# Node pass of a graph network: GRU differences kept in PSUM, four row buffers instead of two, and the first gathers of the next stage moved to the end of the pass

## The chip, the cores and the metric

The kernel runs on one core of one Trainium2 chip. The metric is device time in microseconds (us) of one launch, the median of the runs shown. A profiled execution has a span, from its first to its last instruction, and its own time, which is slightly longer.

## The reference

The network has four pre-normalised layers on 100,000 nodes with 64 features and 50,000 edges; each adds its result to `x`. Only the first two matter here.

```python
h = relu(layernorm(x));  x = x + segment_sum(h[src] * edge_weight[:, None], dst)      # layer 0
h = relu(layernorm(x))                                                                # layer 1, 4 steps:
#   a    = segment_sum(transformed[etypes, src], dst)       (transformed = h @ W[k] + b[k])
#   r, z = sigmoid(...), sigmoid(...) of a and feat;  n = tanh(i_n + r * h_n)
#   feat = (1 - z) * n + z * feat                           (computed as (feat - n) * z + n)
x = x + feat
```

Two more layers follow (typed messages, attention over the edges of a destination). The edges are sorted by `dst`; the `src` of an edge is random, so its row has to be gathered.

## The kernel before

A node that no edge ends at has `a = 0` in all four steps, so its four GRU updates need only its own row. The kernel uses that. `nodes_and_sum` (L517) does it for all nodes in one pass; nodes with incoming edges get a slot of their own behind the node rows of each table, and `graph_round` (L1253) runs the four steps for these slots, gathering the rows of the sources from the table of that step.

`nodes_and_sum` has two parts. First `norm` normalises the nodes (49 pairs of 1024-row groups) and writes the table `f0_rows` (`m.tab[0]`) and `h_and_label` (`m.ht`: the row, a label and a sign). Then `loop_nodes` (L494) runs `body(j)` for j from 0 to 51 on every engine, each a software-pipelined turn of 8 slots that does one pair's four GRU updates on two stages (FIRST, SECOND), with x added and the second norm begun. In the turns j = 24 (`TURN`) to 49 (`SUMMED` - 1) each body also does two chunks of 1024 edges of layer 0's sum ("summing"): TensorE turns the weighted rows, VectorE scans them along the sorted edges, and the result is normalised into the slots. j = 50 and 51 drain the pipeline.

One GRU update on VectorE is four instructions: `argument` (L1094, reads `p_n` in PSUM), `subtract` (L1104: `dif` = f - cand), `multiply` (L1111: `dif` = `dif` * zg) and `finish` (L1120: fT = `dif` + cand). `dif`, f, cand and zg lie in SBUF. The PSUM banks `p_s[0]` and `p_s[1]` are used by the edge sum only.

GpSimd (POOL) issues all indirect DMAs, in program order (L757): x rows of 25 chunks by destination (`gather_x`), then 392 label moves (L798, each writes 128 slot numbers over the labels of `h_and_label`), which have to be complete before any source row is gathered, and then for each of 49 chunks: confirm earlier stores (`stored_x`, which raises `s_moved`), some `gather_x`, `gather_h` of the chunk's source rows into `g[c % 2]` (eight indirect DMAs of 128 rows; it waits until ScalarE has taken chunk c - 2), and `store_x` of the x rows gathered in the same turn. ScalarE's `weigh` (L1017) waits for `gather_h(c)`, multiplies the rows by the edge weight and copies labels and signs out; chunk 0 is weighed in slot 6 of j = 23, so ScalarE waits there for the label moves and the first gather. SyncE's queue issues the ordinary loads and stores in the order of L702; `load_sum` waits for `s_moved`.

At the end of a stage all engines meet at a barrier (`release`, L100). `graph_round` then starts with `gather_rows` (L437), again eight indirect DMAs per chunk through a ring of four buffers; TensorE's first instruction of a chunk (L1347) waits for the chunk's rows.

Of the kernel before, what the change touches and what calls it, by code (L numbers as in the profile page):

```python
# [133 lines left out]
def allocate(nc, ctx, ins, out):  # L134
# [47 lines left out]
    m.alpha = dram("alpha", [1, EP])  # L182
    return m
# [253 lines left out]
def gather_rows(nc, pool, table, idx, g, s_read, s_g):  # L437

    for c in range(C):
        if c >= RING:  # L440
            for s, per_chunk in s_read:
                pool.wait_ge(s, per_chunk * (c - RING + 1))
        for j in range(8):
            nc.gpsimd.indirect_dma_start(  # L444
                out=g[:, c % RING, j, :], out_offset=None, in_=table,
                in_offset=bass.IndirectOffsetOnAxis(ap=idx[:, 8 * c + j:8 * c + j + 1], axis=0)).then_inc(s_g[c % RING], 16)
# [61 lines left out]

FIRST, SECOND = range(2)
# [7 lines left out]
def nodes_and_sum(nc, m):  # L517

    GR = 16
    with ExitStack() as ctx:  # L520
# [23 lines left out]
        g = sb("g", [P, 2, 8, HW])  # L544
# [7 lines left out]
        fs0 = sb("fs0", [P, 2, 8, D])  # L552
        fs0T = sb("fs0T", [P, 2, L])
# [45 lines left out]
        s_g = [sem(f"gathered{b}") for b in range(2)]  # L599
# [157 lines left out]
        def _(pool):  # L757
# [17 lines left out]
            def gather_h(c):  # L775
                if c >= 2:
                    pool.wait_ge(s_lb, 2 * (c - 1))
                for j in range(8):
                    nc.gpsimd.indirect_dma_start(  # L779
                        out=g[:, c % 2, j, :], out_offset=None, in_=m.ht,  # L780
                        in_offset=bass.IndirectOffsetOnAxis(ap=m.src_i[:, 8 * c + j:8 * c + j + 1], axis=0)).then_inc(s_g[c % 2], 16)
# [21 lines left out]
            begun, stored = X_EARLY, X_EARLY  # L803
            for c in range(C):
                due = min(C, max(c + 4, X_EARLY + (c + 1) * (C - X_EARLY) // C))
                for k in range(stored, begun):
                    stored_x(k)
                stored = begun
                for k in range(begun, due):
                    gather_x(k)  # L810
                gather_h(c)
                for k in range(begun, due):
                    store_x(k)
                begun = due
# [144 lines left out]
        def _(act):  # L959
# [57 lines left out]
            def weigh(c, b):  # L1017
                if live(c, C):
                    act.wait_ge(s_g[b], landed(c, b, 8))
                    if not is_below(c, 2):  # L1020
                        act.wait_ge(s_t, c - 1)
                    for k in range(8):
                        ins_ = nc.scalar.activation(w[:, b, k], g[:, b, k, 0:D], ACT.Copy, scale=m.ew_t[:, bass.ds(8 * c + k, 1)])
                    ins_.then_inc(s_w, 1)
                    nc.scalar.copy(m.lab_i[:, bass.ds(8 * c, 8)], g[:, b, :, D]).then_inc(s_lb, 1)
                    nc.scalar.copy(m.sgn_t[:, bass.ds(8 * c, 8)], g[:, b, :, D + 1]).then_inc(s_lb, 1)
# [8 lines left out]
            def body(j, summing):  # L1035
                one, two = j - 1, j - 2
                for q in range(8):
# [15 lines left out]
                    if summing and q == 2:  # L1053
                        weigh(window(j, 1), 1)
                    if q == 6 and (summing or is_last(j, TURN)):
                        weigh(window(j, 2), 0)

            loop_pairs(act, norm)
            loop_nodes(act, body)

        @block.vector
        def _(dve):
# [34 lines left out]
            def subtract(i, stage, t, u):  # L1097
# [6 lines left out]
                nc.vector.tensor_tensor(dif[:, stage, u], f, cand[:, stage, u], ALU.subtract).then_inc(s_chg[stage], 1)  # L1104

            def multiply(i, stage, t, u):
                n = 4 * i + 2 * t + u
                d = dif[:, stage, u]
# [4 lines left out]
            def finish(i, stage, t, u):  # L1113
# [6 lines left out]
                nc.vector.tensor_tensor(fT[:, stage, u, t, :], dif[:, stage, u], cand[:, stage, u], ALU.add).then_inc(s_f[stage], 1)  # L1120
# [80 lines left out]
            def body(j, summing):  # L1201
                one, two, n2 = j - 1, j - 2, j - 3
                for q in range(8):
                    b = q // 4
                    before = window(j, b - 1)
# [10 lines left out]
                    if live(at, NI):  # L1216
                        subtract(at, *last)
# [8 lines left out]
                    if live(i, NI):  # L1226
                        finish(i, *done)
# [8 lines left out]
                    if live(at, NI):  # L1236
                        multiply(at, *last)
# [15 lines left out]
def graph_round(nc, m, step):  # L1253

    last = step == 3
    with ExitStack() as ctx:
        a = Names(nc, ctx, f"step{step}")
        sb, ps, sem = a.sb, a.ps, a.sem
        g = sb("g", [P, RING, 8, D])
# [18 lines left out]
        s_g = [sem(f"gathered{q}") for q in range(RING)]  # L1278
# [55 lines left out]
        def _(pool):  # L1334
            gather_rows(nc, pool, m.tab[step], m.lab_i, g, [(s_t, 1)], s_g)
# [799 lines left out]
```

## Time and profile before

| | us |
|---|---|
| median of 3 runs | 5949.03 |
| lowest, highest | 5932.62, 5961.59 |
| profiled execution, its own time | 5957.04 |
| its span | 5955.3 |
| mean granted TensorE clock | 0.875 of 2.4 GHz |

Busy shares of the span: TensorE (PE) 68%, VectorE (DVE) 67%, ScalarE (ACT) 45%, GpSimd (POOL) 71%. They are averages over stages that differ, so the text reads stage by stage. By the start times of the instructions, the norm part and the loads end at about 357 us, bodies without the edge sum run to about 955 us, a hole follows to 1058 us, the bodies with the sum and the drain end at 2131 us, and the four graph steps run to about 4323 us. A row of the view of groups gives a group's count, busy time, the mean ns of one instruction, and the idle time of the engine ahead of them with what ended it; a row of the timeline gives start, duration, engine and line, and in brackets the idle time before it.

### The profile page before, as it was taken

To read this page: it belongs to the slowest core of one execution; us is meant where nothing else is said; L and a number is where in the kernel's file an instruction comes from. 1 tells how busy PE (TensorE), PEld (TensorE's weight loads), DVE (VectorE), ACT (ScalarE), POOL (GpSimd) and SP (SyncE) were. 2 spreads that over 40 slices of the span, in tenths; PEclk is the share of its full clock that TensorE was granted. 3 is DMA by queue.
4 is the path that set the end of the run, shared out by engine and by line. 5 is a ranking of instruction groups with operands and counts; after the bars stand their busy time and mean duration, and the time that the engine had idled before them with its cause. 6 is when DMAs were issued, how large, how long until landed. Compare 5 with 4: busy or idle time off the path is not lost. (4 is left out here: it accounts for less than half of the span.)

```text
span 5955.3 us, 70478 instructions
## 1 busy us (share of the span) xinstructions
PE 4060.6 (68%) x13097; PEld 2035.1 (34%) x13097; DVE 4017.7 (67%) x6524; ACT 2675.7 (45%) x4759; POOL 4213.3 (71%) x3993
## 2 busy tenths in 40 slices
PE   0059994788887879988997999899978861113221
PEld 0024452444444434433443444344434430001110
DVE  7779993788888767766776777577745555555331
ACT  2357772666665645545554555455433321220000
POOL 6768887666666257767776777677577757774777
PEclk9999997899998889999999999899989985555555
DMA  7854442565665444444443444455456642223331
GB/s 230 287 179 166 153 161 76 169 195 185 191 198 182 155 122 132 133 121 115 133 132 106 132 132 132 117 154 147 138 131 156 155 121 79 79 79 106 101 104 57
DMA packets 717709, 840.02 MB, mean 141 GB/s; under 512 B 167744, under 2 KB 367877, under 8 KB 717593
## 3 DMA queue, kind: packets, MB, share of 16 engines
q1 hardware_dynamic: 585657, 712.02, 37.0%
q0 software_dynamic: 129872, 125.48, 10.9%
q10 hardware_dynamic: 2064, 1.32, 0.1%
q14 instruction: 86, 0.70, 0.0%
q8 instruction: 30, 0.49, 0.0%
HBM read 429.74 MB, written 412.51 MB: 141 GB/s over the span
## 5 line engine op out<-in xcount | busy, mean ns | idle before, releaser
L444 POOL DMA_INDIRECT step_g<-f_rows,lab_i x1568 | 1576.7, 1006 | 700.4 <-issue 476.6
L798 POOL DMA_INDIRECT h_and_label<-slot,lab_at x392 | 564.6, 1440 | 140.1 <-issue 122.6
L1487 DVE COPY_PREDICATED step_p_m<-step_mask,step_wb 128x512 f32<-128x512 uint8 x588 | 413.0, 702 | 328.2 <-ACT step_wb L1434 276.4
L1395 PE MATMUL step_p_w<-step_gT,wT 128*128 128x512 f32 x1176 | 609.1, 600 | 6.2 <-ACT step_wb L1434 6.2
L779 POOL DMA_INDIRECT nd_g<-h_and_label,src_i x392 | 434.3, 1108 | 232.7 <-issue 112.8
L771 POOL DMA_INDIRECT nd_xg<-in_x,dst_i x392 | 428.4, 1093 | 153.4 <-issue 138.6
L2043 POOL DMA_INDIRECT out<-attend_o,last_i x392 | 405.5, 1034 | 178.4 <-issue 119.1
L444 POOL DMA_INDIRECT typed_g<-h_rows,lab_i x392 | 392.4, 1001 | 166.8 <-issue 119.2
L1094 DVE SCALAR_TENSOR_TENSOR nd_pre<-nd_p_n,bias,nd_rg 128x512 f32<-128x512 f32 x392 | 292.5, 746 | 302.3 <-ACT nd_rg L981 262.9
L444 POOL DMA_INDIRECT logits_g<-h_rows,lab_i x392 | 371.7, 948 | 153.0 <-issue 119.2
L1434 ACT ACTIVATE step_wb<-step_p_w,bias 128x512 f32<-128x512 f32 x588 | 401.0, 682 | 131.0 <-PE step_p_w L1395 128.8
L985 ACT ACTIVATE nd_zg<-nd_p_z,bias 128x512 f32<-128x512 f32 x392 | 268.4, 685 | 298.0 <-PE nd_p_z L851 298.0
L478 PE MATMUL logits_p_t<-ident,logits_hs 128*128 128x128 f32 x196 | 53.2, 427 | 449.5 <-DVE logits_hs L1840 449.5
L478 PE MATMUL nd_p_in<-ident,nd_f0r 128*128 128x128 f32 x392 | 72.9, 318 | 411.5 <-DMA nd_f0r<-f_rows 327.0
L992 ACT ACTIVATE nd_cand<-nd_pre,bias 128x512 f32<-128x512 f32 x392 | 284.3, 725 | 141.6 <-DVE nd_pre L1094 141.6
L478 PE MATMUL nd_p_out<-ident,nd_fT 128*128 128x128 f32 x1568 | 238.8, 275 | 119.7 <-DVE nd_fT L1120 118.8
L846 PE MATMUL nd_p_r<-nd_fT,wT 128*128 128x512 f32 x588 | 307.3, 605 | 10.5 <-ACT nd_rg L981 10.5
L1457 DVE SCALAR_TENSOR_TENSOR step_pre<-step_p_n,bias,step_rg 128x512 f32<-128x512 f32 x196 | 147.1, 751 | 242.9 <-ACT step_rg L1422 242.9
L478 PEld LDWEIGHTS nd_p_out<-ident,nd_fT 128*128 128x128 f32 x1568 | 190.2, 141 | 348.5 <-issue 348.5
L849 PE MATMUL nd_p_n<-nd_fT,wT 128*128 128x512 f32 x588 | 303.3, 597 | 0.0
L851 PE MATMUL nd_p_z<-nd_fT,wT 128*128 128x512 f32 x588 | 301.4, 594 | 0.0
L1409 ACT ACTIVATE step_p_m<-step_p_m,bias 128x512 f32<-128x512 f32 x196 | 129.8, 662 | 366.4 <-PE step_p_m L1359 366.4
(292 smaller groups left out, 9968.6 us busy)
## 6 DMA issues: line engine op xcount, KB each, us to landing
f_rows<-nd_ro SPq DMA_DIRECT2D x294, 256.0 KB
step_mask<-masks SPq DMA_DIRECT2D x392, 160.0 KB
h_rows<-nd_cen SPq DMA_DIRECT2D x98, 512.0 KB, 3.7
step_fT<-f_turned SPq DMA_DIRECT2D x196, 256.0 KB
f_turned<-step_fn SPq DMA_DIRECT2D x147, 256.0 KB, 2.0
f_rows<-step_rows SPq DMA_DIRECT2D x147, 256.0 KB
h_and_label<-nd_hx SPq DMA_DIRECT2D x49, 528.0 KB, 4.7
f_rows<-nd_h SPq DMA_DIRECT2D x49, 512.0 KB, 3.1
```

The source lines that it names most:

```text
L444: nc.gpsimd.indirect_dma_start(out=g[:, c % RING, j, :], out_offset=None, in_=table, in_offset=bass.IndirectOffsetOnAxis(ap=idx[:, 8 * c + ...
L478: mm = pe.transpose(out[:, k * P:(k + 1) * P], rows[:, k * P:(k + 1) * P], ident)
L771: nc.gpsimd.indirect_dma_start(out=xg[:, c % RING, j * D:(j + 1) * D], out_offset=None, in_=m.ins["x"], in_offset=bass.IndirectOffsetOnAxi ...
L779: nc.gpsimd.indirect_dma_start(out=g[:, c % 2, j, :], out_offset=None, in_=m.ht, in_offset=bass.IndirectOffsetOnAxis(ap=m.src_i[:, 8 * c + ...
L798: nc.gpsimd.indirect_dma_start(out=flat, out_offset=bass.IndirectOffsetOnAxis(ap=m.lab_at[:, t:t + 1], axis=0), in_=m.slot[:, t:t + 1], in ...
L846: pe.matmul(p_r[:], lhsT=m.wT[:, HR, :], rhs=f, start=True, stop=True).then_inc(s_gr[stage], 1)
L849: pe.matmul(p_n[stage][:], lhsT=m.wT[:, HN, :], rhs=f, start=True, stop=True).then_inc(s_gn[stage], 1)
L851: pe.matmul(p_z[:], lhsT=m.wT[:, HZ, :], rhs=f, start=True, stop=True).then_inc(s_gz[stage], 1)
L1395: pe.matmul(p_w[:], lhsT=m.wT[:, WK + k, :], rhs=gT[:, h], start=True, stop=True).then_inc(s_w, 1)
L1434: nc.scalar.activation(wb[:, k - 1], p_w[:], ACT.Identity, bias=m.bias[:, B_K + k:B_K + k + 1]).then_inc(s_wb, 1)
L1487: nc.vector.copy_predicated(p_m[h][:], mask[:, h, k + 1], wb[:, k - 1]).then_inc(s_sel, 1)
L2043: nc.gpsimd.indirect_dma_start(out=m.out, out_offset=bass.IndirectOffsetOnAxis(ap=m.last_i[:, 8 * c + k:8 * c + k + 1], axis=0), in_=o[:, ...
```

## The change

- VectorE's `subtract` writes the difference to the PSUM bank `p_s[stage]` instead of `dif` in SBUF, `multiply` works in place there, and `finish` reads it there, in the bodies without the edge sum (j up to 22, and 50 and 51). In the others `dif` in SBUF is used as before. `subtract` waits in addition for the `finish` that read the bank last.
- `g` has four buffers, and `gather_h(c)` waits until chunk c - 4 is taken. `fs0` and `fs0T` now lie in the space of `xa`, which the norm part has finished with. ScalarE's loop is written two bodies at a time, since the buffer number goes by the parity of j.
- In GpSimd's loop over chunks the x rows gathered in one turn are stored at the start of the next and confirmed at the start of the one after; `due` runs to c + 6 instead of c + 4.
- Behind that loop GpSimd waits for all labels and for the stores of the slot rows, and then issues the 32 gathers of chunks 0 to 3 of graph step 0, into `m.g_step`, which all four steps now use as their ring. Step 0 itself begins to gather at chunk 4.

```diff
...
+    m.g_step = sb("g_step", [P, RING, 8, D])
+    m.s_ahead = [nc.alloc_semaphore(f"gathered_ahead{q}") for q in range(RING)]
...
-def gather_rows(nc, pool, table, idx, g, s_read, s_g):
-    for c in range(C):
+def gather_rows(nc, pool, table, idx, g, s_read, s_g, begin=0):
+    for c in range(begin, C):
...
+def loop_twice(eng, body):
+    def turned(j, summing):
+        body(j, summing, (j - TURN) % 2)
+    for j in range(4):
+        turned(j, False)
+    with eng.Fori(0, TURN - 5) as k:
+        body(k + 4, False, 0)
+    turned(TURN - 1, False)
+    for j in range(TURN, TURN + 3):
+        turned(j, True)
+    with eng.Fori(0, (SUMMED - 3 - (TURN + 3)) // 2) as k:
+        for odd in (1, 0):
+            body(2 * k + TURN + 4 - odd, True, odd)
+    for j in range(SUMMED - 3, NI + 3):
+        turned(j, j < SUMMED)
...
-        g = sb("g", [P, 2, 8, HW])
+        g = sb("g", [P, RING, 8, HW])
...
-        fs0 = sb("fs0", [P, 2, 8, D])
-        fs0T = sb("fs0T", [P, 2, L])
+        fs0 = xa[:, 0].rearrange("p (b j) d -> p b j d", b=2)
+        fs0T = xa[:, 1].rearrange("p (b j) d -> p b (j d)", b=2)
...
-        s_g = [sem(f"gathered{b}") for b in range(2)]
+        s_g = [sem(f"gathered{q}") for q in range(RING)]
...
             def gather_h(c):
-                if c >= 2:
-                    pool.wait_ge(s_lb, 2 * (c - 1))
+                if c >= RING:
+                    pool.wait_ge(s_lb, 2 * (c - RING + 1))
...
-                        out=g[:, c % 2, j, :], out_offset=None, in_=m.ht,
-                        in_offset=bass.IndirectOffsetOnAxis(ap=m.src_i[:, 8 * c + j:8 * c + j + 1], axis=0)).then_inc(s_g[c % 2], 16)
+                        out=g[:, c % RING, j, :], out_offset=None, in_=m.ht,
+                        in_offset=bass.IndirectOffsetOnAxis(ap=m.src_i[:, 8 * c + j:8 * c + j + 1], axis=0)).then_inc(s_g[c % RING], 16)
...
-            begun, stored = X_EARLY, X_EARLY
+            stored = moved = begun = X_EARLY
             for c in range(C):
-                due = min(C, max(c + 4, X_EARLY + (c + 1) * (C - X_EARLY) // C))
+                due = min(C, max(c + 6, X_EARLY + (c + 1) * (C - X_EARLY) // C))
+                for k in range(moved, stored):
+                    stored_x(k)
+                moved = stored
...
-                    stored_x(k)
+                    store_x(k)
...
+                begun = due
...
-                for k in range(begun, due):
-                    store_x(k)
-                begun = due
+            pool.wait_ge(s_lb, 2 * C)
+            for k in range(2):
+                pool.wait_ge(s_frs[k], landed(C - 1 - k, k, 1))
+            for c in range(RING):
+                for j in range(8):
+                    nc.gpsimd.indirect_dma_start(
+                        out=m.g_step[:, c, j, :], out_offset=None, in_=m.tab[0],
+                        in_offset=bass.IndirectOffsetOnAxis(ap=m.lab_i[:, 8 * c + j:8 * c + j + 1], axis=0)).then_inc(m.s_ahead[c], 16)
...
         @block.tensor
...
-            def weigh(c, b):
+            def weigh(c, q):
+                b = q % 2
...
-                    act.wait_ge(s_g[b], landed(c, b, 8))
+                    act.wait_ge(s_g[q], arrived(c, q, 8))
...
-                        ins_ = nc.scalar.activation(w[:, b, k], g[:, b, k, 0:D], ACT.Copy, scale=m.ew_t[:, bass.ds(8 * c + k, 1)])
+                        ins_ = nc.scalar.activation(w[:, b, k], g[:, q, k, 0:D], ACT.Copy, scale=m.ew_t[:, bass.ds(8 * c + k, 1)])
...
-                    nc.scalar.copy(m.lab_i[:, bass.ds(8 * c, 8)], g[:, b, :, D]).then_inc(s_lb, 1)
-                    nc.scalar.copy(m.sgn_t[:, bass.ds(8 * c, 8)], g[:, b, :, D + 1]).then_inc(s_lb, 1)
+                    nc.scalar.copy(m.lab_i[:, bass.ds(8 * c, 8)], g[:, q, :, D]).then_inc(s_lb, 1)
+                    nc.scalar.copy(m.sgn_t[:, bass.ds(8 * c, 8)], g[:, q, :, D + 1]).then_inc(s_lb, 1)
...
-            def body(j, summing):
+            def body(j, summing, odd):
...
-                        weigh(window(j, 1), 1)
+                        weigh(window(j, 1), 2 * odd + 1)
...
-                        weigh(window(j, 2), 0)
+                        weigh(window(j, 2), 2 * (1 - odd))
...
-            loop_nodes(act, body)
+            loop_twice(act, body)
...
         @block.vector
...
-            def subtract(i, stage, t, u):
+            def difference(stage, t, u, summing):
+                return dif[:, stage, u] if summing else p_s[stage][:]
+            def subtract(i, stage, t, u, summing):
...
-                nc.vector.tensor_tensor(dif[:, stage, u], f, cand[:, stage, u], ALU.subtract).then_inc(s_chg[stage], 1)
-            def multiply(i, stage, t, u):
+                if not summing and not (is_below(i, 1) and t == 0 and u == 0):
+                    dve.wait_ge(s_f[stage], n)
+                nc.vector.tensor_tensor(difference(stage, t, u, summing), f, cand[:, stage, u], ALU.subtract).then_inc(s_chg[stage], 1)
+            def multiply(i, stage, t, u, summing):
...
-                d = dif[:, stage, u]
+                d = difference(stage, t, u, summing)
...
-            def finish(i, stage, t, u):
+            def finish(i, stage, t, u, summing):
...
-                nc.vector.tensor_tensor(fT[:, stage, u, t, :], dif[:, stage, u], cand[:, stage, u], ALU.add).then_inc(s_f[stage], 1)
+                nc.vector.tensor_tensor(fT[:, stage, u, t, :], difference(stage, t, u, summing), cand[:, stage, u], ALU.add).then_inc(s_f[stage], 1)
...
+                    near = summing or is_last(j, TURN)
+                    if q == 0 and (is_last(j, TURN) or is_last(j, SUMMED + 1)):
+                        near_done = not near
+                    else:
+                        near_done = near
...
-                        subtract(at, *last)
+                        subtract(at, *last, near)
...
-                        finish(i, *done)
+                        finish(i, *done, near_done)
...
-                        multiply(at, *last)
+                        multiply(at, *last, near)
...
     with ExitStack() as ctx:
...
-        g = sb("g", [P, RING, 8, D])
+        g = m.g_step
...
-        s_g = [sem(f"gathered{q}") for q in range(RING)]
+        if step == 0:
+            s_g = m.s_ahead
+            a.sems.extend(s_g)
+        else:
+            s_g = [sem(f"gathered{q}") for q in range(RING)]
...
         @block.gpsimd
...
-            gather_rows(nc, pool, m.tab[step], m.lab_i, g, [(s_t, 1)], s_g)
+            gather_rows(nc, pool, m.tab[step], m.lab_i, g, [(s_t, 1)], s_g, RING if step == 0 else 0)
...
         @block.tensor
...
```

## Rows read from the trace of the kernel before

**Rows 1.** Busy us by stretch (x instructions), clock, DMA share, GB/s.
```profile
357.00:954.00 597.00, 570.56 (x1972) 294.49 (x1972) 541.58 (x815) 430.86 (x719) 496.33 (x323) 1.00 0.44 152
954.00:1058.00 104.00, 1.44 (x9) 0.85 (x8) 1.68 (x3) 1.18 (x4) 77.46 (x80) 0.52 0.09 21
1058.00:2131.00 1073.00, 862.37 (x3312) 499.31 (x3312) 903.43 (x1683) 669.01 (x1437) 640.79 (x599) 0.91 0.59 183
```

**Rows 2.** Timeline around 1050 us, all engines.
```profile
1046.09 1.00 POOL L779 DMA_INDIRECT nd_g<-h_and_label,src_i  x1 [1.38 <-DMA h_and_label<-slot,lab_at]
...
1057.46 2.02 ACT L1023 ACTIVATE nd_w<-nd_g,ew_t 128x64 f32<-128x64 f32 x8 [102.82 <-DMA nd_g<-h_and_label,src_i]
```

**Rows 3.** Line L798 until 954 us: ns min/median/max, starts.
```profile
L798 POOL DMA_INDIRECT h_and_label<-slot,lab_at x323: 971/1352/4954, 357.5 to 949.6; - x162
```

**Rows 4.** Timeline of POOL at 713 us.
```profile
713.30 4.43 POOL L798 DMA_INDIRECT h_and_label<-slot,lab_at  x1 [0.30 <-issue]
```

**Rows 5.** Timeline of DVE under the same instruction.
```profile
713.33 0.69 DVE L1120 TENSOR_TENSOR nd_fT<-nd_dif,nd_cand 128x512 f32<-128x512 f32 x1
713.93 1.22 DVE L1137 SCALAR_TENSOR_TENSOR nd_cen<-nd_st,nd_xb 128x1024 f32<-128x1024 f32 x1
715.06 1.22 DVE L1141 TENSOR_TENSOR nd_xo<-nd_xb,bias 128x1024 f32<-128x1024 f32 x1
716.20 0.68 DVE L1111 TENSOR_TENSOR nd_dif<-nd_dif,nd_zg 128x512 f32<-128x512 f32 x1
716.80 0.74 DVE L1094 SCALAR_TENSOR_TENSOR nd_pre<-nd_p_n,bias,nd_rg 128x512 f32<-128x512 f32 x1
```

**Rows 6.** Groups of DVE instructions from 357 to 954 us.
```profile
L1104 DVE TENSOR_TENSOR nd_dif<-nd_fT,nd_cand 128x512 f32<-128x512 f32 x132 | 90.0, 682 | 1.6 <-ACT nd_cand L992 1.6
...
L1127 DVE TENSOR_TENSOR nd_xb<-nd_xb,nd_p_out 128x512 f32<-128x512 f32 x42 | 28.6, 681 | 0.2 <-DMA nd_xb<-in_x 0.2
```

**Rows 7.** Groups of DVE instructions over the whole run.
```profile
L1487 DVE COPY_PREDICATED step_p_m<-step_mask,step_wb 128x512 f32<-128x512 uint8 x588 | 413.0, 702 | 328.2 <-ACT step_wb L1434 276.4 <-DVE step_carry L472 51.8
...
L1182 DVE TENSOR_TENSOR_SCAN nd_tot<-nd_gate,nd_carry,nd_p_s 128x512 f32<-128x512 uint8 x49 | 62.2, 1269 | 0.0
```

**Rows 8.** Line L1141, one per body: without, with the sum.
```profile
L1141 DVE TENSOR_TENSOR nd_xo<-nd_xb,bias x21: 1217/1220/1222, 426.1 to 951.4; 128x1024 f32<-128x1024 f32 x21
...
L1141 DVE TENSOR_TENSOR nd_xo<-nd_xb,bias x25: 1209/1212/1248, 1087.5 to 2058.7; 128x1024 f32<-128x1024 f32 x25
```

**Rows 9.** Timeline of DVE, line L1141 in two late bodies.
```profile
2020.53 1.22 DVE L1141 TENSOR_TENSOR nd_xo<-nd_xb,bias 128x1024 f32<-128x1024 f32 x1
...
2058.73 1.22 DVE L1141 TENSOR_TENSOR nd_xo<-nd_xb,bias 128x1024 f32<-128x1024 f32 x1
```

**Rows 10.** Waits from 1060 to 2030 us: total, times, longest.
```profile
ACT nd_w L1023 <- DMA nd_g<-h_and_label,src_i: 65.4, 23, 8.4
```

**Rows 11.** Groups of POOL instructions from 1058 to 2131 us.
```profile
L779 POOL DMA_INDIRECT nd_g<-h_and_label,src_i x383 | 425.7, 1111 | 228.8 <-issue 110.3 <-DMA x_of_dst<-nd_xg 64.6 <-ACT sgn_t L1026 48.4
L771 POOL DMA_INDIRECT nd_xg<-in_x,dst_i x192 | 201.7, 1050 | 72.4 <-issue 57.6 <-DMA x_of_dst<-nd_xg 14.8
```

**Rows 12.** Tile nd_g: the line that takes the labels.
```profile
L1025 ACT CAST lab_i<-nd_g x49: 186/188/194, 1059.4 to 2027.8; 128x8 f32 x40, 128x8 int32<-128x8 f32 x9
```

**Rows 13.** Timeline of SP: the last store of slot rows.
```profile
2062.13 1.18 SPq L688 DMA_DIRECT2D f_rows<-nd_fs  x1
```

**Rows 14.** Timeline of POOL: the first gather of step 0.
```profile
2131.14 0.94 POOL L444 DMA_INDIRECT step_g<-f_rows,lab_i  x1 [131.36 <-POOLq L103]
```

**Rows 15.** Lines L444 and L1407 in graph step 0.
```profile
L444 POOL DMA_INDIRECT step_g<-f_rows,lab_i x392: 938/944/1466, 2131.1 to 2643.5; - x196
...
L1407 ACT COPY step_gT<-step_p_t x49: 574/586/587, 2143.5 to 2648.2; 128x512 f32<-128x512 f32 x49
```

**Rows 16.** Waits of PE in graph step 0.
```profile
PE step_p_t L478 <- DMA step_g<-f_rows,lab_i: 59.1, 47, 22.3
```

## The prediction

> **What bounds the kernel now.** I read the stretches of the span first, then the timeline around the idle one, then the waits of the engines in each stretch. Busy shares of the whole run say little here, because three places are held up by POOL for three different reasons.
>
> *The hole.* From 954 to 1058 us PE, DVE and ACT do nothing, at half the clock, while POOL is busy for 77 us [rows 1]. ACT has waited 102.82 us for the first gathered rows when it starts at 1057.46 us, so it was ready at 954.6 us; the gather began at 1046.09 us, directly behind the label moves [rows 2]. The hole is the label moves being late. Why they are: 323 of the 392 start from 357.5 to 949.6 us, 1.839 us apart, while the shortest takes 0.971 us [rows 3], and 0.30 us of issue lie between two [rows 4]: 1.27 us when free, so 0.57 us each is lost. The move that took 4.43 us shows the cause [rows 4]: from 713.33 us on VectorE ran `finish`, two norm instructions and `multiply` back to back, all with two operands in SBUF, and the move got on just as `argument`, whose one operand is in PSUM, had started at 716.80 us: 713.3 + 0.04 + 3.46 (of waiting) + 0.93 [rows 5]. The reader should see that POOL is shut out by a run of VectorE instructions with two SBUF operands, and let in by the first that has one.
>
> *The bodies with the sum.* Their L1141 rows go from 1087.5 to 2058.7 us in 24 steps, 40.47 us each; without the sum a step is (951.4 - 426.1) / 20 = 26.27 us [rows 8]. ACT waits in 23 places, 65.4 us in all, for gathered rows [rows 10]. POOL itself stands still for 64.6 and 14.8 us for the store of x rows that it has just issued, and 48.4 us for one of the two buffers [rows 11].
>
> *Graph step 0.* PE waits for gathered rows in 47 places [rows 16], as POOL issues 392 gathers one after the other for 512 us [rows 15].
>
> **Part 1, the differences in PSUM.** Per body without the sum VectorE has 8 `subtract`, 8 `multiply`, 8 `finish` of 0.60 us from start to start (713.33 to 713.93) and two norm instructions of 2.27 us together [rows 5] that shut POOL out: 16.7 of 26.27 us, 64%. After the change `multiply` and `finish` have one SBUF operand, like L1094 and L1127; `subtract` keeps two. Left are 8 x 0.60 + 2.27 = 7.1 us, 27%, and no longer in long runs. The loss of a move lies between two ends. By share it is 0.57 x 27 / 64 = 0.24 us, so 1.51 us a move and the last at 357.5 + 392 x 1.51 = 949 us. By the mean rest of a run that a move meets, (8 x 0.60 squared + 2.27 squared) / (2 x 26.27) = 0.15 us, so 1.42 us and 914 us. I take the second, since [rows 4, 5] show a move waiting for the end of the run and no longer. From the last move to ACT's start it is some 14 us (two label periods ahead of 1046.09 to 1057.46 [rows 2]): 928 us, ahead of the 954.6 us at which ACT wants it. The hole goes: -102.8 us. By the later end 8 us of it would stay.
>
> The Trainium skill (SBUF — State Buffer, "SBUF: two separate sides") says that a VectorE instruction with two SBUF inputs takes a port pair that GpSimd needs, and counts inputs alone; [rows 4, 5] agree, with 3.46 us of waiting. No run here shows two SBUF inputs with a PSUM output; by that rule `subtract` still shuts POOL out, as counted above, and if it did not, the labels would end earlier still, which buys nothing once the hole is gone.
>
> What it costs on VectorE: 16 instructions per body that write or read PSUM. One that reads PSUM takes 681 ns against 682 with both operands in SBUF [rows 6]. None of the three writes PSUM in this trace; the nearest row is a predicated copy into PSUM, 702 ns with three inputs [rows 7]. From 0 to 0.02 us each is at most 0.3 us per body, and VectorE has (597.0 - 541.6) / 597.0 x 26.27 = 2.4 us idle per body while PE is busy for 96% of this stretch [rows 1]. I take nothing. If that cover went, 0.3 us x 24 bodies would be 8 us. The new wait of `subtract` is for a `finish` of the slot before, with `multiply` and `argument` between; behind it on VectorE stand `finish` and `multiply` of the same slot, for which PE and ACT wait, but it is met when it is reached.
>
> The Trainium skill (Perfetto Trace Analysis, "Optimizing Scalar/DVE Operations") speaks against this: it gives a VectorE instruction about 60 ns of overhead on SBUF and 125 ns on PSUM. By it 16 x 0.065 = 1.0 us per body, 25 us if nothing hid it. [rows 6] do not show that difference, and the 2.4 us would cover it.
>
> **Part 2, four buffers and later stores.** A body in which no gather is late: 2020.53 to 2058.73 us, 38.20 us [rows 9]; the last chunk is weighed in it, its labels are out at 2027.8 us [rows 12] and all gathers were issued before. So the 24 steps lose 24 x (40.47 - 38.20) = 54 us, in line with ACT's 65.4 us of waits, part of which another chain covers. POOL's own work here is 392 x (1.11 + 0.30) + 192 x (1.05 + 0.30) + 24 x 0.6 = 826 us [rows 11] against 24.5 x 38.2 = 936 us; it keeps up if it no longer stands still. It will not: a store is now confirmed with at least eight gathers (11 us) between, and a buffer is asked for four chunks (76 us) after it was filled. The dense stretch is chunks 38 to 43, where `due` adds a full chunk of x rows each: 8 x 1.41 + 8 x 1.35 + 0.6 = 22.7 us against 19.1 us per chunk, 22 us short over six, out of a lead of some 60 us. `s_moved` rises one turn later, but when ScalarE weighs chunk c it stands at c + 4 or more, and `load_sum` behind that chunk wants c + 3, so SyncE's queue and the row stores behind it are not held. Ends: nothing, and 54 us. I take 54.
>
> **Part 3, the gathers ahead.** The last store of slot rows is issued at 2062.13 us [rows 13]; 32 gathers of 0.944 + 0.30 us [rows 4, 15] take 40 us, with landing some 2105 us, ahead of the 2131.14 us at which step 0 starts [rows 14]; at the contended 1.84 us it would be 59 us, still inside. POOL had nothing to do there for 131.36 us. So they cost nothing; if the cover were gone, the pass would end later by what sticks out. Step 0 now takes 2648.2 - 2131.1 = 517.1 us to its last chunk [rows 15]. With 4 chunks there, the first gather goes out 1.5 us in, then 360 x (2643.5 - 2131.1) / 391 = 472 us, then 4.7 us: 478 us, -39. PE alone, without its waits past the first, would need 504.7 - (59.1 - 22.3) = 468 us [rows 15, 16], so it comes close to being the bound itself. The low end is the first chunk's latency alone, 2143.5 - 2131.1 less 1.5 us for the turn: -11. I take -36, near the upper end, because POOL's count is plain.
>
> **Sum.** -102.8 - 54 - 36 = -193 us. The profiled execution took 5957.0 us: 5764 us. It stands 8 us above the median of the runs; I forecast 5762 us.
>
> **Rivals.** (A) The change does not do what it says to the port: `multiply` and `finish` still shut POOL out, and the hole stays. For it: no row has VectorE working in place in PSUM against a waiting POOL. Against: [rows 5], where one PSUM operand was enough. 5762 + 103 = 5865 us. Chance 0.07. (B) The gathers stay late in the bodies with the sum, as POOL, now dense, meets more of VectorE there, or fails in chunks 38 to 43; half to all of the 54 us is lost: 5789 to 5816 us. Chance 0.12. (C) Step 0 is bound by its own chain right behind the four chunks, so that only the first latency goes: 5787 us. Chance 0.10. (D) Slower: VectorE writing to PSUM is so slow that it, and not PE, sets the bodies without the sum. For x us more per instruction a body grows by 16x - 2.4 us, 24 times; this eats the 193 us from x = 0.65 on, that is 1.33 us instead of 0.68, more than the scan's 1.27 us on as many columns [rows 7]. At 1.6 us it would be 24 x 12.3 = 295 us, 6057 us. Chance 0.03. (E) More: without late gathers the bodies with the sum fall below 38.2 us, as VectorE is busy for only 903.4 of 1073 us there [rows 1]; 1 to 2 us per body, 5714 to 5738 us. Chance 0.06. The forecast keeps 0.62.
>
> **How the numbers follow.** Half a per cent, 30 us, is about what a measurement of this kernel can tell from no change. A range of 5725 to 5835 us holds the forecast, B, C and half of E; A, D and the rest, 0.13, lie outside. Faster: all but D and a sliver for a mishap in all three parts, 0.95; same 0.02; slower 0.03.
>
> **What would show it.** Label moves with a median near 0.97 us instead of 1.352, the last before 950 us, no ACT wait of more than a few us there, and a clock that stays at 1.0; L1104, L1111, L1120 at 0.68 to 0.70 us; steps of 38.2 us between L1141 rows and no ACT wait for `nd_g`; the 32 gathers over before the barrier; step 0's last chunk 480 us behind its start. It is wrong if the hole is still there, if the body without the sum is longer than 26.3 us, or if the waits for gathers in the sum have only moved.

## The result, and the profile after

| | median us | lowest, highest | runs |
|---|---|---|---|
| before | 5946.59 | 5932.62, 5961.59 | 4 |
| after | 5808.70 | 5804.84, 5816.35 | 4 |

The ratio is 0.9769, with an interval of 0.9743 to 0.9796: 138 us faster. The forecast was 5762 us, 185 us under this median of before, so the gain came out 47 us smaller. The profiled execution of after took 5816.35 us, with a span of 5814.6 us, 140.7 us under the span of before; the accounts below are made between spans.

**The hole is gone.** The first view is the stretches of after, in the columns of [rows 1]: busy time and count of each engine, clock, DMA share, GB/s.

```profile
357.00:954.00 597.00, 566.11 (x1960) 291.65 (x1961) 538.12 (x810) 428.93 (x715) 452.54 (x423) 1.00 0.46 154
954.00:1060.00 106.00, 87.92 (x350) 50.59 (x349) 92.75 (x168) 71.90 (x160) 84.35 (x75) 0.95 0.65 203
```

From 954 us on, where PE had stood still at a clock of 0.52, it is now busy for 87.9 of 106 us at 0.95. The label moves show why, as in [rows 3]: ns of the shortest, median and longest, then the first and last start.

```profile
L819 POOL DMA_INDIRECT h_and_label<-slot,lab_at x392: 971/974/2060, 360.5 to 911.6; - x196
```

The median fell from 1352 to 974 ns, the longest from 4.95 to 2.06 us, and the last move starts at 911.6 us; the forecast was 914. Two moves lie (911.6 - 360.5) / 391 = 1.409 us apart. By its group on the page of the profile (busy us, mean ns behind the bar) a move takes 1.076 us on average, 0.10 us more than the median:

```profile
L819 POOL DMA_INDIRECT h_and_label<-slot,lab_at x392 | 421.9, 1076 | 154.2 <-issue 130.1
```

Which VectorE instruction still shuts POOL out is seen by laying each of the 335 moves from 430 to 905 us beside the VectorE instruction that was running 0.04 us after its start: of 211 that met `argument`, `multiply`, `finish` or `add_x`, each with one operand in PSUM, none took over 1.05 us; of 71 that met `subtract` 52 did, and all 17 that met `xo`, which has both inputs in SBUF. `subtract` has two inputs in SBUF and its output in PSUM. Of the 36 others, 18 met the norm's sum over `xb`, which has one input (none held), 17 met `cen`, the first of the two norm instructions, with two inputs in SBUF (one held), and one met nothing. So meeting two SBUF inputs is not enough: the 16 moves under `cen` and 18 of the 19 under `subtract` that were free had begun before VectorE's instruction did, by up to 0.03 us, and the last met the end of one. Sorted by the instruction that was running at the move's own start, 69 of the 71 moves under `subtract` and `xo` were held, and one of the 264 others. A held one, POOL and then VectorE (start, duration, instruction):

```profile
459.47 1.47 POOL L819 DMA_INDIRECT h_and_label<-slot,lab_at  x1 [0.30 <-issue]
```

```profile
459.42 0.69 DVE L1140 TENSOR_TENSOR nd_p_s<-nd_fT,nd_cand 128x512 f32<-128x512 f32 x1
460.02 0.68 DVE L1156 TENSOR_TENSOR nd_fT<-nd_p_s,nd_cand 128x512 f32<-128x512 f32 x1
```

The move took 0.50 us more than a free one, and from 459.47 + 0.04 to the start of `finish` at 460.02 it is 0.51 us. The wait ends with the first instruction that has an input in PSUM. By the Trainium skill (SBUF — State Buffer, "SBUF: two separate sides") a VectorE instruction with two SBUF inputs takes the port; of its output nothing is said there. These rows agree, and show that an output in PSUM frees nothing.

**What it costs on VectorE.** The groups of VectorE from 380 to 930 us (busy us and mean ns behind the bar), to be read against [rows 6, 7]:

```profile
L1147 DVE TENSOR_TENSOR nd_p_s<-nd_p_s,nd_zg 128x512 f32<-128x512 f32 x167 | 114.9, 688 | 0.1
L1156 DVE TENSOR_TENSOR nd_fT<-nd_p_s,nd_cand 128x512 f32<-128x512 f32 x166 | 113.3, 682 | 0.0
L1140 DVE TENSOR_TENSOR nd_p_s<-nd_fT,nd_cand 128x512 f32<-128x512 f32 x124 | 85.7, 691 | 0.8 <-ACT nd_cand L1022 0.8
```

Against the 682 ns of [rows 6], writing PSUM costs 9 ns, working in place there 6 ns, reading it nothing. (`multiply` and `finish` took 684 and 686 ns in the kernel before; like for like the three cost 9 ns together.) The 125 ns against 60 ns of the Trainium skill (Perfetto Trace Analysis, "Optimizing Scalar/DVE Operations") would make 65 ns each; these rows do not show it, and the measurement decides.

**The bodies with the sum.** The `xo` instruction marks one per body, as in [rows 8]:

```profile
L1177 DVE TENSOR_TENSOR nd_xo<-nd_xb,bias x25: 1209/1212/1246, 988.6 to 1920.7; 128x1024 f32<-128x1024 f32 x25
```

That is (1920.7 - 988.6) / 24 = 38.84 us a body, against 40.47. The waits of POOL from 960 to 1930 us (us in all, times, longest) show that it has stopped being late:

```profile
POOL nd_g L800 <- issue: 106.7, 350, 0.3
POOL nd_g L800 <- ACT sgn_t L1057: 74.6, 16, 9.5
POOL nd_xg L792 <- issue: 56.1, 184, 0.3
POOL nd_g L800 <- DMA x_of_dst<-nd_xg: 0.9, 3, 0.3
```

It now waits for ScalarE to free a buffer, 74.6 us, and hardly for a store. Among ScalarE's waits in the same stretch none for `nd_g` is left.

**The gathers ahead and step 0.** The 32 gathers, and what POOL waited for before the first; then the turn of PE that opens step 0, and the lines of step 0 that answer [rows 15].

```profile
L842 POOL DMA_INDIRECT g_step<-f_rows,lab_i x32: 943/947/4266, 1930.1 to 1977.8; - x32
its engine sat idle before it (us, times) until:
  DMA f_rows<-nd_xa: 107.6, 1
```

```profile
1990.84 0.66 PE L480 MATMUL step_p_t<-ident,g_step 128*128 128x128 f32 x2 [10.70 <-PEq L103]
```

```profile
L446 POOL DMA_INDIRECT g_step<-f_rows,lab_i x360: 942/947/1467, 1992.2 to 2474.0; - x180
...
L1452 ACT COPY step_gT<-step_p_t x49: 572/575/586, 1992.0 to 2480.8; 128x512 f32<-128x512 f32 x49
```

They are finished 12 us ahead of the barrier, so they cost nothing. Step 0 runs from 1990.7 to its last chunk at 2480.8 us: 490.1 us instead of 517.6 (2130.6 to 2648.2), and not the 478 to 481 forecast. PE's waits from 1990 to 2481 us, in place of [rows 16]:

```profile
PE step_p_r L1427 <- DVE step_carry L474: 22.9, 46, 0.6
PE step_p_t L480 <- PEq L103: 10.7, 1, 10.7
```

No wait for gathered rows is left, but 46 waits for VectorE's `carry`, 0.5 us in each chunk, stand in its place: 465 us of busy PE, these 22.9 us and 2.3 us of waits for ScalarE make the 490.

**The account.** Between the two spans: up to the first body with the sum -98.9 us, the 24 bodies -39.1, the drain -1.9, step 0 -27.5, everything behind step 0 **+26.7**; together -140.7. The last term was not forecast. Steps 1 and 2 took 510.0 and 509.2 us from first to last chunk against 500.4 and 500.6 before.

### The profile page after: what moved, and what is told of

Same layout as the page of the kernel before. It is cut to its first block and busy times, and to the rows that moved or that the text cites. A ratio compares the mean times of both kernels' runs of the same rounds, so it can differ in the third digit from the quotient of the medians.

```text
span 5814.6 us, 70583 instructions
## 1 busy us (share of the span) xinstructions
PE 4044.3 (70%) x13097; PEld 2025.6 (35%) x13097; DVE 4016.2 (69%) x6524; ACT 2673.8 (46%) x4759; POOL 4118.6 (71%) x3993
## 5 line engine op out<-in xcount | busy, mean ns | idle before, releaser
L446 POOL DMA_INDIRECT g_step<-f_rows,lab_i x1536 | 1573.5, 1024 | 577.2 <-issue 467.1
L1532 DVE COPY_PREDICATED step_p_m<-step_mask,step_wb 128x512 f32<-128x512 uint8 x588 | 412.6, 702 | 320.4 <-ACT step_wb L1479 275.8
L792 POOL DMA_INDIRECT nd_xg<-in_x,dst_i x392 | 448.2, 1143 | 139.0 <-issue 139.0
L819 POOL DMA_INDIRECT h_and_label<-slot,lab_at x392 | 421.9, 1076 | 154.2 <-issue 130.1
```

The source lines that it names most:

```text
L446: nc.gpsimd.indirect_dma_start(out=g[:, c % RING, j, :], out_offset=None, in_=table, in_offset=bass.IndirectOffsetOnAxis(ap=idx[:, 8 * c + ...
L792: nc.gpsimd.indirect_dma_start(out=xg[:, c % RING, j * D:(j + 1) * D], out_offset=None, in_=m.ins["x"], in_offset=bass.IndirectOffsetOnAxi ...
L819: nc.gpsimd.indirect_dma_start(out=flat, out_offset=bass.IndirectOffsetOnAxis(ap=m.lab_at[:, t:t + 1], axis=0), in_=m.slot[:, t:t + 1], in ...
L1532: nc.vector.copy_predicated(p_m[h][:], mask[:, h, k + 1], wb[:, k - 1]).then_inc(s_sel, 1)
```

## The experiments

Kernels were compared with runs of the kernel before on the same chip. "Alone" means without the other two parts. Theory: the three parts are independent, and each is worth what its stage shows. Rivals: the parts overlap, because one of them alone ends two of the losses; and the shared ring of step 0 slows the later steps.

**Part 1 alone: the kernel before with the differences in PSUM**, `multiply` and `finish` changed like `subtract`. Two buffers, the old stores and no gathers ahead stay.

```diff
-nc.vector.tensor_tensor(dif[:, stage, u], f, cand[:, stage, u], ALU.subtract)
+nc.vector.tensor_tensor(difference(stage, t, u, summing), f, cand[:, stage, u], ALU.subtract)
```

> The kernel before with the differences in PSUM alone (two row buffers, the old order of stores, no gathers ahead). My theory, that VectorE instructions with two SBUF operands shut POOL out and one PSUM operand lets it in: the last label move at about 912 us, no hole at 955 us, bodies with the sum at 40.5 us as before, step 0 as before: some 5947 - 103 = 5844 us. Rival, that the hole went through POOL's other order and buffers: the last label move near 1044 us and 5947 us.

Measured: 5821.30 us against 5926.24, ratio 0.9818 (0.9799 to 0.9837), -105 us. The moves end at 910.7 us and the hole is gone, as said. Its bodies with the sum, by the same row:

```profile
L1146 DVE TENSOR_TENSOR nd_xo<-nd_xb,bias x25: 1210/1214/1243, 986.3 to 1919.0; 128x1024 f32<-128x1024 f32 x25
```

38.86 us a body, with two buffers and the old order of the stores, and no wait of ScalarE for gathered rows. POOL's waits from 1060 to 1930 us:

```profile
POOL nd_g L779 <- ACT sgn_t L1026: 88.5, 17, 6.9
...
POOL nd_xg L771 <- DMA x_of_dst<-nd_xg: 9.3, 3, 3.9
POOL nd_g L779 <- DMA x_of_dst<-nd_xg: 3.4, 1, 3.4
```

POOL enters the sum with its buffers full, since the moves end 44 us before ScalarE asks, and the waits for its own stores (64.6 and 14.8 us in [rows 11]) shrink to 12.7 us. So most of the late gathers were a second effect of the late moves.

**Parts 2 and 3 without part 1**: the difference stays in SBUF throughout.

```diff
-near = summing or is_last(j, TURN)
+near = True
```

> The changed kernel with the differences back in SBUF throughout. My theory: label moves of 1.44 us on average, the last near 1044 us, ScalarE waiting some 100 us at 955 us, everything behind as in the changed kernel: 5809 + 100 = 5909 us. Rival: the label moves stay short, 5809 us.

Measured: 5888.84 us against 5926.24, ratio 0.9932 (0.9914 to 0.9951), -37 us. The hole is back (ScalarE waits 101.8 us), and the bodies are at 38.79 us all the same. Part 2 ends the late gathers too, but behind part 1 there are none left for it to end.

**Which half of part 2: two buffers with the later stores, and four buffers with the old stores**, both with the difference in SBUF throughout. The first two lines are the first kernel's; the others the second's, in which each store goes out again behind the gathers of its own turn.

```diff
-g = sb("g", [P, RING, 8, HW])
+g = sb("g", [P, 2, 8, HW])
...
-due = min(C, max(c + 6, X_EARLY + (c + 1) * (C - X_EARLY) // C))
+due = min(C, max(c + 4, X_EARLY + (c + 1) * (C - X_EARLY) // C))
...
+for k in range(begun, due):
+    store_x(k)
```

> The changed kernel with the differences in SBUF throughout (the hole is there) and two row buffers, the new order of stores kept. If the later stores are what ends the late gathers in the bodies with the sum: 38.8 us each and no waits of ScalarE for gathered rows. If the four buffers are: 39.5 to 40.5 us with ScalarE waiting in most bodies.

> The changed kernel with the differences in SBUF throughout and the old order of stores, four row buffers kept. If the buffers are what ends the late gathers: 38.8 us a body. If the order of stores is: 39.5 to 40.5 us with waits.

Measured, in a single run each: 5921.99 and 5901.61 us; the kernel before took 5928.59 to 5968.17 there. With the later stores and two buffers a body is 38.85 us and ScalarE waits for no gathered row in the sum; with four buffers and the old stores 39.23 us and 13.2 us of waits. POOL's waits between 1060 and 1930 us, first the later stores, then the old:

```profile
POOL nd_g L800 <- ACT sgn_t L1057: 75.7, 16, 6.9
...
POOL nd_g L800 <- DMA x_of_dst<-nd_xg: 0.3, 1, 0.3
```

```profile
POOL nd_g L800 <- DMA x_of_dst<-nd_xg: 74.7, 20, 5.3
...
POOL nd_xg L792 <- DMA x_of_dst<-nd_xg: 12.0, 3, 5.7
```

It is the later stores that take POOL's waits for them away. With four buffers and the old stores the 13.2 us of waits are those for chunks 44 and 45, and one body, the 22nd of 24, takes 49.9 us; with two buffers and the later stores the longest body takes 39.8 us. This body, old stores:

```profile
L1176 DVE TENSOR_TENSOR nd_xo<-nd_xb,bias x2: 1211/1226/1242, 1905.4 to 1955.3; 128x1024 f32<-128x1024 f32 x2
```

So four buffers alone do not end the last late gathers. What else they give could not be told from the mean of the bodies, as the last pair of kernels shows.

**All but part 3.**

```diff
-for c in range(RING):
-    for j in range(8):
-        nc.gpsimd.indirect_dma_start(out=m.g_step[:, c, j, :], ...)
```

> The changed kernel without the 32 gathers at the end of the pass; step 0 gathers all its chunks itself, g_step stays. My theory: step 0 to its last chunk takes 517 us again instead of 490, and nothing else moves: 5809 + 27 = 5836 us. Rival, that the gathers ahead or the ring's state are what makes steps 1 and 2 nine us longer each than before (510.0 and 509.2 against 500.5 and 500.7 us from first to last chunk): these go back to 500.6 us and the whole is only 9 us longer, 5818 us.

Measured: 5813.36 us against 5926.24, ratio 0.9811 (0.9792 to 0.9829). Step 0 ends 515.2 us behind the pass, and PE waits for gathered rows again:

```profile
PE step_p_t L479 <- DMA g_step<-f_rows,lab_i: 58.2, 46, 22.5
```

So part 3 is worth 515.2 - 490.1 = 25 us in its stage. The ratios agree but do not prove it: 0.9811 against 0.9769 is 25 us, with intervals that overlap by a little (against the two later measurements of after, 0.9764 and 0.9762 below, they do not).

**A ring of its own for steps 1 to 3.** Is the +27 us behind step 0 the shared buffer?

```diff
-g = m.g_step
+g = m.g_step if step == 0 else sb("g", [P, RING, 8, D])
```

> The changed kernel with a ring of its own for each of the steps 1 to 3, as before; step 0 keeps the one that lives through the whole run. If where the ring lies is what makes steps 1 and 2 nine us longer each: 500.6 us each and 5791 us. If their length varies by how the gathers of POOL happen to fall against VectorE's instructions: each anywhere from 500 to 511 us, and 5809 us within 10 us.

Measured: 5793.49 us against 5926.24, ratio 0.9772 (0.9754 to 0.9790), the same ratio as after. Steps 1 and 2 took 504.9 and 505.8 us, between the two traces. That does not decide it.

**The changed kernel again, unedited.**

> The changed kernel once more, unedited, for the length of steps 1 and 2 from first to last chunk, 510.0 and 509.2 us in its first profile, and 500 to 502 us in the kernel before. If the change itself makes them longer: 505 to 510 us again. If it is how the gathers fall against VectorE's instructions in an execution: about 500 us as likely, and then 5800 us or less beside a kernel before of 5947 us.

Measured: 5793.13 us against 5927.94, ratio 0.9764 (0.9743 to 0.9785). The row of step 1 in the first trace of after, and in this one:

```profile
L1452 ACT COPY step_gT<-step_p_t x49: 574/586/587, 2520.7 to 3030.7; 128x512 f32<-128x512 f32 x49
```

```profile
L1452 ACT COPY step_gT<-step_p_t x49: 573/586/587, 2519.0 to 3019.7; 128x512 f32<-128x512 f32 x49
```

510.0 us in the one, 500.7 in the other, from the same code (step 2: 509.2 and 503.0). The change alone does not make the steps long. The kernel before was faster on this chip too, 5927.94 against 5946.59 us, so the ratio compares, not the time. In this trace POOL issued the last gather of step 0 at 2456.4 us, 22.6 us ahead of the last chunk, and the step took 490.0 us all the same, with 22.8 us of waits for `carry`: it is PE's own chain that sets it.

**How much of a move's loss is the run of VectorE instructions: PSUM for the first stage only.**

```diff
-return dif[:, stage, u] if summing else p_s[stage][:]
+return dif[:, stage, u] if summing or stage == SECOND else p_s[stage][:]
```

> The changed kernel with the differences in PSUM for the stage FIRST only. If a label move waits for the end of the run of two-SBUF instructions that it meets: runs per body of four times 0.6 and 0.6, three of 1.2 and one of 3.5 us, squares summed 19.2 against 35 with all in SBUF and 8 with all in PSUM; between the measured losses of 0.57 and 0.13 us that is about 0.32 us, 1.59 us a move, the last at about 982 us and a wait of ScalarE of 40 us. By the share of time held (45% against 64% and 27%) it is 0.36 to 0.40 us, the last at 1000 to 1015 us and a wait of 60 to 75 us.

Measured in a single run: 5820.38 us; last move 960.3 us, ScalarE's wait 19.7 us (40 and 60 to 75 us expected).

```profile
L819 POOL DMA_INDIRECT h_and_label<-slot,lab_at x392: 972/974/4430, 357.3 to 960.3; - x196
```

The pitch is 603.0 / 391 = 1.542 us, a loss of 0.27 us a move. Both laws give too much, but the one by runs (last move 982 us) is nearer than the one by share (1000 to 1015 us), as it was for the whole change (914 and 949 forecast, 911.6 measured).

**Does the low clock set 38.8 us? Matmuls to fill PE's waits in the bodies with the sum**, into banks that are written anew before they are read: two a body in the first kernel, issued ahead of PE's wait for `finish`; three there and two more in each half body in the second.

```diff
+for k in range(fill):
+    pe.matmul(p_out[:], lhsT=m.ident[:], rhs=m.wT[:, 0:4, :]..., start=True, stop=True)
...
+for k in range(2):
+    pe.matmul(p_s[q // 4][:], lhsT=m.ident[:], rhs=m.wT[:, 0:4, :]..., start=True, stop=True)
```

> The changed kernel with two more matmuls of 512 columns on TensorE in each body with the sum, into the bank p_out, just before the wait for the slot-0 finish, where TensorE idles 2.7 us and behind which its clock is at half for 3.4 or 6.8 us in each body. If that clock is what makes the bodies 38.84 us and not 38.2 or less: the clock stays at 1.0, bodies of 37 us, some 24 x 1.8 = 43 us less. Rival, that VectorE's chain sets the bodies: 38.8 us still, or longer by the 1.7 us of the added matmuls where they come too late.

> The changed kernel with more filling: three matmuls of 512 columns into p_out ahead of the slot-0 finish, and two into p_s ahead of the wait for x1 in both halves of the body, so that TensorE has work in the idle times of 2.7, 1.7 and 1.7 us. If TensorE's clock is what makes the bodies with the sum 38.84 us: less than 60 us at half clock in them instead of 116, and bodies of 37 to 38 us. Rival, that VectorE's chain sets them: 38.8 us or more, whatever the clock.

Measured: 5807.10 us against 5952.89 (0.9762, 0.9735 to 0.9788) and 5816.30 against 5927.94 (0.9805, 0.9784 to 0.9825). The stretch from 1000 to 1900 us in after, and in the second kernel:

```profile
1000.00:1900.00 900.00, 747.56 (x2968) 436.78 (x2967) 791.23 (x1505) 595.81 (x1294) 593.00 (x547) 0.94 0.63 195
```

```profile
1000.00:1900.00 900.00, 841.23 (x3258) 465.22 (x3258) 782.10 (x1488) 593.78 (x1276) 585.84 (x545) 0.98 0.62 192
```

The first left the clock at 0.94 and the body at 38.81 us, so it tests nothing. The second raised the clock to 0.98, and the body went to 39.29 us. A higher clock bought with matmuls does not pay here. It does not follow that the clock is harmless: with the filling, PE is busy for 93% of the stretch and may itself be the bound. What sets 38.8 us stays open.

**Both kernels unedited, with a trace of each, on one chip.** The medians of before on other chips were up to 20 us lower, although the first trace of before has short steps 1 and 2.

> The kernel before, unedited, with a trace of its own on the chip of this series. Open is where its median of 5926 to 5928 us on other chips comes from, when the traced execution of 5957.0 us has steps 1 and 2 at 500 us each. If the kernel's own stages vary in the hole and in the sum bodies (theory 1: labels contended to a different degree), its pass ends at 2105 to 2120 us instead of 2130.6, the hole is 80 to 95 us or the sum body 39.8 to 40.2 us, and steps 1 and 2 stay at 500 to 502 us. If they vary in the graph steps (theory 2), the pass ends at 2129 to 2133 us and the stretch behind it is 20 us shorter than the 3824.7 us of the first trace.

> The changed kernel, unedited, on the same chip as the kernel before with a trace. Pass end 1987 to 1994 us, sum body 38.8 us, step 0 488 to 492 us. Theory 1: the differences by stage to the kernel before on this chip (hole, sum bodies, step 0) then add up to the measured 133 to 139 us with nothing left over. Theory 2: they add up to 165 to 170 us, and 25 to 35 us are lost in steps 1 to 3 or behind them, whose places this trace would show.

Measured: 5949.06 us over 10 runs (1.0004 against the runs of before beside it, which have a median of 5947.64), and 5808.73 us, ratio 0.9762 (0.9746 to 0.9778). The second trace of before, bodies with the sum, and ScalarE's wait for gathered rows in them:

```profile
L1141 DVE TENSOR_TENSOR nd_xo<-nd_xb,bias x25: 1209/1211/1217, 1091.5 to 2030.7; 128x1024 f32<-128x1024 f32 x25
```

```profile
ACT nd_w L1023 <- DMA nd_g<-h_and_label,src_i: 12.6, 2, 7.7
```

The same code as in [rows 8, 10], and a body of 39.13 us instead of 40.47, with 12.6 us of waits instead of 65.4. The hole is the same (103.0 us of waiting). The 12.6 us are again the waits for chunks 44 and 45 alone, in one body of 50.0 us; the first trace of before has two such bodies, of 49.6 and 53.0 us, and smaller waits before them:

```profile
L1141 DVE TENSOR_TENSOR nd_xo<-nd_xb,bias x2: 1211/1212/1212, 1904.3 to 1954.3; 128x1024 f32<-128x1024 f32 x2
```

Steps 1 and 2 of before took 510.0 and 506.4 us here, as long as in the first trace of after:

```profile
L1407 ACT COPY step_gT<-step_p_t x49: 574/586/587, 2659.1 to 3169.1; 128x512 f32<-128x512 f32 x49
```

What differs is POOL, which issues the 392 gathers of a step back to back. Its group in step 1 of before, from 2674 to 3190 us of the first trace and from 2646 to 3171 us of the second:

```profile
L444 POOL DMA_INDIRECT step_g<-f_rows,lab_i x392 | 390.2, 995 | 149.9 <-issue 119.2 <-POOLq L103 30.7
```

```profile
L444 POOL DMA_INDIRECT step_g<-f_rows,lab_i x392 | 399.3, 1019 | 150.2 <-issue 119.2 <-POOLq L103 31.0
```

These 9.1 us are nearly all of the 9.6 us between the steps, and step 1 of after (399.4 us, and 390.6 us in the trace of the kernel run again) shows the same. All gathers that took over 1 us in these four steps began while VectorE ran a part of its scan in SBUF (L470, L472 in after) or its predicated copy (L1487, L1532 in after), which has its inputs in SBUF and its output in PSUM. Under the copy they lost 5.6 and 6.2 us in the short steps, 14.9 and 16.4 us in the long ones. So by these traces it is the same hold as with the label moves, and a step is long when the copy holds more gathers.

Neither theory holds as written: the hole did not vary, and both the bodies and the steps did. The account of this pair, span against span (5941.2 and 5808.8): up to the first body with the sum -103.4 us, bodies -6.8, drain +0.9, step 0 -27.1, behind it +4.0; together -132.4. So -99 to -103 and -27 are the change's in both pairs; -7 to -39 in the bodies and +4 to +27 behind step 0 depend on which execution of either kernel was traced. Parts 2 and 3 without part 1 side with the second trace of before: -27 and -8 make 35 of the 37 us measured there, where -27 and -40 would make 67. The four-buffer kernel's mean of 39.23 us is within that scatter of before; that it has the same late body says more.

No kernel is clearly faster than the changed one: the ring of its own (0.9772) and the first filling (0.9762) lie inside the intervals of after (0.9769, 0.9764, 0.9762).

## Why the prediction was right and wrong

The sign and the range were right; the size was 47 us too large. Between the two profiled spans the forecast's 193 us became 141, and the steps share the difference of 52 us as follows. (5764 us was the sum for the profiled execution, which stood 8 us above the median; carried over to the median it would have been 5756, not 5762.)

- **Part 1 was right, mechanism and size.** Its -102.8 us came as -98.9 and -103.4. The one choice in it, the law by runs over the law by share, gave the last move to within 3 us. That it came so close is in part luck: the moves took 1.076 us on average, so they waited 0.10 us each and not 0.15, as 16 of the 17 that met `cen` got in ahead of it, and three pauses of 3.1 to 4.6 us between moves, which the law has not, added 0.03. VectorE's cost of nothing nearly held: 24 instructions a body touch PSUM, not 16, and three of them cost 9 to 15 ns, 0.1 us a body; bodies without the sum went from 26.27 to 26.35 us, 1.7 us over 20 of them and just past the 26.3 us that was named as a sign of being wrong.
- **Part 2 failed: "the 24 steps lose 24 x (40.47 - 38.20) = 54 us".** Both numbers of the difference were single samples. 38.20 us was one body; the bodies of after take from 38.0 to 39.8 us, and the mean over 24 is 38.8 to 38.9 in every trace without late gathers (but for the second filling), which takes 15 us off. 40.47 us was one execution; in another it was 39.13, which takes off 32 more. And what there was to gain belonged to part 1 as well: with it alone the body was 38.86 us. The step put the waits down to buffers and stores, as is right for the one or two bodies of 50 us, and overlooked that a POOL that enters the sum 44 us early has the slack to hide them. The statement that POOL would no longer stand still was right for the stores only: it stands still for ScalarE, at no cost.
- **Part 3 was mis-sized: -36 us, and -27.5 and -27.1 measured.** The price of the gathers themselves was nothing, as said. The step took PE's 468 us, from before, as what remains once the rows are there. But [rows 16] were read where PE's waits for rows hid its wait for VectorE's `carry`. That wait came out as 22.9 us, and 468 + 22.9 = 491 us is close to what step 0 took (490.1 and 492.7), above POOL's 478. POOL's count was short as well: the 360 gathers took 481.8 us in the first trace of after and not 472, as more of them were held, but 465.9 us in the trace of the kernel run again, where the step took 490.0 us too.
- **Not foreseen: steps 1 and 2 vary by 10 us each.** In five traces of the two unedited kernels they took 500 to 510 us; the first trace of before had both short, the first of after both long. That is 18 of the +26.7 us; the rest, 3 us of step 3 and some 6 us behind it and between the steps, was not followed up. The length follows the time of POOL's gathers, by how many of them VectorE's predicated copy holds; why more in one execution than in another is open. No edit is needed for it, as the kernel before has long steps too. A small effect of the change cannot be excluded: steps 1 and 2 together took 1001 to 1016 us in the four traces without part 3, 1001 to 1019 us in the ten with it.

The rivals: A (port not freed) is refuted by the moves, D (slow writes to PSUM) by 691 ns, E (bodies under 38.2 us) by 38.8. B gave about the right time, 5789 to 5816 us, for a wrong reason: no gather is late. C named the right bound for step 0, its own chain, but set it at 506 us, not 490.

## What to carry to other kernels

A loss that follows another in time may be its consequence: before two edits are each credited with a stage, ask whether the first leaves the second anything to gain. A wait that is read from a trace bounds the gain only down to the next wait on the same engine, and that one is hidden as long as the first stands. A term that is the difference of two durations needs a second trace of the kernel before, as single bodies and single executions scattered here by as much as the term itself. And a mean over a loop is worth taking apart: in two of the three traces with more than 1 us of late gathers one body of 24 held them all.

## What the runs showed of the hardware

- An indirect DMA's issue on POOL that begins while VectorE runs an instruction with two SBUF inputs waits for the end of the run of such instructions, also where the output is in PSUM (69 of 71 moves that began under `subtract` or `xo`); under an instruction with an input in PSUM, or with one input, it is not held (0 of 211, 0 of 18). VectorE's instructions do not show it: they took 682 ns where POOL waited for them (`subtract` before) and 682 ns where it did not (`finish` after).
- Graph steps that are paced by gathers of 128 rows took between 500 and 510 us for the same code, as the mean gather took 0.995 to 1.019 us, and the bodies with the sum of the kernel before 39.13 and 40.47 us.
